# Joint attention's value products and three other pieces of a one-core fused model placed anew

## Chip, cores and metric

The kernel runs on one core of a Trainium2 chip. The metric is device time in microseconds (us) of one execution. The engines are TensorE (PE, with PEld for its weight loads), VectorE (DVE), ScalarE (ACT), GpSimd (POOL) and SyncE (SP, which issues DMAs); each works through its own list of instructions in order, and semaphores hold them back where data crosses from one to another.

## What is computed

16 sequences of 64 image tokens and 77 text tokens, 128 channels. Cut to what matters:

```python
img = noisy_tokenizer(patches)            # w = W + sigma * noise, two products, gate, W3, position
txt = embed(x_txt)                        # gather + position
for l in range(4):                        # text encoder, 8 heads of 16
    h = layer_norm(txt); q, k, v = h@Wq+bq, h@Wk+bk, h@Wv+bv
    txt = txt + causal_attention(q, k, v) @ Wo + bo
    txt = txt + gelu(layer_norm(txt)@W1+b1) @ W2 + b2
h = concat(img, layer_norm(txt))          # 141 tokens a sequence
x = layernorm(h); q, k, v, u = x@Wqkv.., x@Wu
mask = (band | glob) & causal             # no key beyond the 71st is ever allowed
h = h + (silu(attention(q, k, v, mask)) * u) @ Wout
x = layernorm(h)
gate = top3(sigmoid(x@gate_w) + bias)     # 16 experts, the 3 affinities normalised to sum 1
h = h + shared_swiglu(x) + sum_e gate[e] * swiglu_e(x)
```

Because of the mask the joint attention needs the keys and values of 71 positions a sequence only: the 64 image tokens and the first 7 text tokens (`K_JOINT` = 71, `S_IMG` = 64).

## The kernel before, in words

**Tiles.** Tokens lie in 18 tiles of 128: image tiles 0 to 7, text tiles 8 to 17 (the last with 80 rows). `x_tok` holds them by token, `hT`, `qT`, `kT`, `uT`, `ctxT` by channel. Text work goes in three groups of 4, 3 and 3 tiles (`TXT_GROUPS`), the joint projections in five (`ALL_GROUPS`: image 4 and 4, then the text groups), what follows the joint attention in six (`OUT_GROUPS`: image 4, text 4, image 2, text 3, image 2, text 3).

**Order.** Everything is written out by hand: each engine has its own block, and tables of numbers (`QK_ORDER`, `JOINT_ORDER`, `ROUTE_STEPS` and the like) say what comes when. There is no scheduler.

**Start.** GpSimd gathers the embedding rows (L822); VectorE adds the positions (L1516 to L1521), takes the layer-norm moments (L691, L701) and, when GpSimd has the inverse root (L717), normalises (L708). Behind all three groups VectorE prepares the tokenizer's noisy weights (L1534 to L1544) and the constant `pos_b` (L1546), then enters the loop over the layers.

**A text layer.** TensorE transposes the normalised groups (L723), multiplies q and k (L1220, L1222) and v (L1189, for the odd heads once more at other rows, L1200). The second batch of v products waits until VectorE has taken the second group's q (`pe.wait_ge(q_sb, l * NG + 2)`, L1184, taken at L1630). GpSimd spreads the keys of each sequence over a block-diagonal tile (`spread_keys`, L672, into four slots `k_exp`); before the second sequence it adds the output bias to all text tokens (L844) and waits for the keys of all groups. TensorE then goes through ten units of attention (scores L488 and L494, transposes of the probabilities L515, values L532).

**Joint projections.** `JOINT_ORDER` sets them for TensorE and ScalarE, and in part for VectorE. "T" transposes a group, "QKU" is its q, k and u products (L1352), "V" the values of four sequences: for each sequence one product for the 64 image keys (L1322) and one for the 7 text keys (L1325), then four for the odd heads (L1332). VectorE takes the values (L1732, L1736) and the q (L1700), ScalarE k and u (L1055, L1058). After the last, ScalarE copies the even heads' values (L991) and the keys of the 71 positions (L1064, L1065); only then does TensorE start on the scores.

**After the joint attention.** The first groups are projected, normalised and transposed, then routed on VectorE in stages (`routing(part, stage)`, L1807 on: add bias L1813, top 8 L1815, their places L1819, marks L1823, sums, gates). The experts run in 6 chunks of 3 tiles, 17 rounds each (shared expert, then 16), 102 rounds: TensorE makes two products in three passes each (L1416 to L1418) and, two rounds later, the down product (L1457 to L1460); ScalarE takes silu (L1144) and rounds the product (L1152), VectorE multiplies by the gate (L1868) and by the up product (L1874), GpSimd forms the rounding's rest (L945). In the first chunk the gates come from TensorE (L1447), later by DMA from DRAM into a ring in SBUF. The layer norm, logits (L1380) and routing of the last three groups lie inside rounds 8 to 29 (`STATS_STEPS`, `APPLY_STEPS`, `TURN_STEPS`, `LATE_LOGITS`, `ROUTE_STEPS`, `GATE_STEPS`). ScalarE's sigmoid there (L1099, round 19) needs another table than silu, and afterwards the silu table again (L1117).

Of the kernel before, what the change touches and what calls it, by code (L numbers as in the profile page):

```python
# [33 lines left out]
P = 128  # L34
# [42 lines left out]
ROUTE_TILES = [t for t0, nt in OUT_GROUPS for t in range(t0, t0 + nt)]  # L77
ROUTE_GROUPS = [(0, 1), (1, OUT_EARLY), (OUT_EARLY, NO)]
ROUTE_PARTS = [(sum(nt for _, nt in OUT_GROUPS[:a]), sum(nt for _, nt in OUT_GROUPS[:b])) for a, b in ROUTE_GROUPS]
LOGIT_BANKS, GATE_BANK = (6, 1, 4), 7  # L80
# [7 lines left out]
LATE_GATE_BANK = 5  # L88


STATS_STEPS = {8: 3, 9: 4, 10: 5}
APPLY_STEPS = {10: 3, 11: 4, 12: 5}
TURN_STEPS = {12: 3, 14: 4, 16: 5}
LATE_BANK, LATE_LOGITS = 7, 18
# [32 lines left out]
JOINT_ORDER = [("T", 0), ("T", 1), ("QKU", 0), ("QKU", 1), ("T", 2), ("T", 3), ("QKU", 2), ("V", 0), ("T", 4), ("V", 1),  # L127
               ("QKU", 3), ("V", 2), ("QKU", 4), ("V", 3)]
# [55 lines left out]
def expert_steps(step):  # L184

    for r in range(ROUNDS + LAG):
        step(r)

# [36 lines left out]
def build(nc, a, out):  # L225
    ctx = ExitStack()
    with ctx:
# [41 lines left out]
        with ExitStack() as tails:  # L269
# [32 lines left out]
                     after_probs[:, (k - in_ctx) * CHUNK:(k - in_ctx + 1) * CHUNK] for k in range(RING)]  # L302
        slots = qT[:].rearrange("p (k s t) -> p k s t", k=3, s=2)
# [69 lines left out]
        s_grow = [sem(f"s_grow{n}") for n in range(CHUNKS)]  # L373
        s_ring = [sem(f"s_ring{k}") for k in range(RING)]
# [373 lines left out]
        def _(sp):  # L748
# [50 lines left out]
            def store_chunk(n):  # L799

                sp.wait_ge(final_sb, n + 2)
                sp.dma_start(out[n * CHUNK:(n + 1) * CHUNK, :].rearrange("(t p) d -> p t d", p=P),
                             x_tok[:, n * CHUNK_TILES:(n + 1) * CHUNK_TILES, :]).then_inc(s_out, 16)
# [8 lines left out]
            sp.wait_ge(s_out, 16 * CHUNKS)  # L812
# [3 lines left out]
        def _(pool):  # L816
# [112 lines left out]
            def low_tokens(g):  # L929
# [3 lines left out]
                nc.gpsimd.tensor_tensor(h_lo[:, s], hT[:, s], h_hi[:, s].bitcast(F32),  # L933
# [5 lines left out]
            def low_part(r):  # L939
# [7 lines left out]
                if r in STATS_STEPS:  # L947
# [1057 lines left out]
```

## Time and profile before

| | |
|---|---|
| median of 3 runs | 602.75 us (601.5 to 602.8) |
| profiled execution | 603.5 us |
| its span, first to last instruction | 601.7 us |
| mean granted TensorE clock | 0.969 |
| share of the span: PE, PEld, DVE, ACT, POOL | 88%, 71%, 69%, 47%, 53% |
| chain that ended last, by engine | PE 67%, DVE 12%, POOL 8%, issue 8%, ACT 4% |

How to read it: the span is cut into a start (to about 45 us), four layers of 68.8 us each, the joint projections (306 to 346 us), the joint attention (to about 404 us), a passage to the experts (to about 422 us) and the 102 expert rounds. TensorE is busy for most of all this, so time is found where it stands still or is granted half its clock.

### The profile page before, as it was taken

To read this page: it belongs to the slowest core of one execution; us is meant where nothing else is said; L and a number is where in the kernel's file an instruction comes from. 1 tells how busy PE (TensorE), PEld (TensorE's weight loads), DVE (VectorE), ACT (ScalarE), POOL (GpSimd) and SP (SyncE) were. 2 spreads that over 40 slices of the span, in tenths; PEclk is the share of its full clock that TensorE was granted. 3 is DMA by queue.
4 is the path that set the end of the run, shared out by engine and by line. 5 is a ranking of instruction groups with operands and counts; after the bars stand their busy time and mean duration, and the time that the engine had idled before them with its cause. 6 is when DMAs were issued, how large, how long until landed. Compare 5 with 4: busy or idle time off the path is not lost.

```text
span 601.7 us, 13478 instructions
## 1 busy us (share of the span) xinstructions
PE 531.8 (88%) x4812; PEld 429.4 (71%) x4812; DVE 417.9 (69%) x1139; ACT 282.2 (47%) x548; POOL 321.1 (53%) x350
## 2 busy tenths in 40 slices
PE   0569999998999999999977899986998899999997
PEld 0247767686767767686643476665998699999996
DVE  3766867677677866677784368887885867676774
ACT  2215454344534453343621355763466465556563
POOL 6738144751559235760551345963565556666664
PEclk9979999999999999999997989997898999999998
DMA  8200001000100001000010001310042256465660
GB/s 258 87 2 15 3 6 49 13 0 0 29 24 13 0 4 48 0 0 0 0 52 1 1 1 54 91 31 1 0 85 66 79 124 138 111 137 119 134 132 20
DMA packets 23720, 29.01 MB, mean 48 GB/s; under 512 B 3777, under 2 KB 21729, under 8 KB 23554
## 3 DMA queue, kind: packets, MB, share of 16 engines
q1 hardware_dynamic: 21762, 26.37, 18.0%
q10 hardware_dynamic: 1600, 1.52, 0.8%
q0 software_dynamic: 320, 0.63, 0.3%
q8 instruction: 21, 0.34, 0.2%
q14 instruction: 17, 0.14, 0.1%
HBM read 27.21 MB, written 1.30 MB: 47 GB/s over the span
## 4 chain that ended last, share of the span: by engine, by line
PE 67%; DVE 12%; POOL 8%; issue 8%; ACT 4%; DMA 0%; POOLq 0%; DVEq 0%; ACTq 0%; SPq 0%
PE ps L488 7%; PE ps L1307 6%; PE ps L1417 5%; PE ps L1416 5%; PE ps L1418 5%; PE ps L532 4%; PE ps L515 4%; PE ps L1274 4%; PE ps L1460 3%; PE ps L1457 3%; PE ps L1458 2%; PE ps L506 2%; POOL k_exp L672 2%; PE ps L736 2%; POOL x_tok L844 2%
## 5 line engine op out<-in xcount | busy, mean ns | idle before, releaser
L945 POOL TENSOR_TENSOR hg_lo<-qT,hg_hi 128x384 fp32r<-128x384 f32 (+1 forms) x102 | 102.1, 1001 | 71.4 <-ACT hg_hi L1152 64.5
L672 POOL TENSOR_TENSOR k_exp<-kT,const 128x512 f32<-128x512 f32 x80 | 82.7, 1060 | 62.2 <-PE ps L494 22.3
L1144 ACT ACTIVATE qT<-ps 128x384 f32<-128x384 f32 (+1 forms) x102 | 49.3, 484 | 69.0 <-PE ps L1418 69.0
L1416 PE MATMUL ps<-h_hi,w_lo 128*128 128x384 f32 (+1 forms) x204 | 70.3, 345 | 0.3 <-POOL h_lo L933 0.2
L1417 PE MATMUL ps<-h_hi,w_hi 128*128 128x384 f32 (+1 forms) x204 | 68.9, 338 | 0.0
L1418 PE MATMUL ps<-h_lo,w_hi 128*128 128x384 f32 (+1 forms) x204 | 68.7, 337 | 0.0
L715 POOL TENSOR_TENSOR veps<-mv,eps_t 128x3 f32<-128x3 f32 (+2 forms) x36 | 7.3, 204 | 106.6 <-DVE mv L701 106.4
L604 ACT ACTIVATE probsT<-ps 128x512 f32<-128x512 f32 (+2 forms) x58 | 37.4, 645 | 55.6 <-PE ps L515 46.9
L642 DVE TENSOR_REDUCE neg_max<-ps 128x8 f32<-128x512 f32 (+2 forms) x58 | 40.8, 704 | 30.0 <-PE ps L494 22.2
L1874 DVE TENSOR_TENSOR qT<-qT,ps 128x384 f32<-128x384 f32 (+1 forms) x102 | 55.6, 545 | 6.0 <-ACT qT L1144 1.4
L488 PE MATMUL ps<-k_exp,qT 128*64 128x256 f32 x384 | 53.3, 399 | 4.8 <-POOL k_exp L672 2.8
L1868 DVE TENSOR_TENSOR qT<-qT,ctxT 128x384 f32<-128x384 f32 (+1 forms) x60 | 34.5, 576 | 30.5 <-ACT qT L1144 30.4
L1152 ACT ACTIVATE hg_hi<-qT 128x384 fp32r<-128x384 f32 (+1 forms) x102 | 52.3, 513 | 6.1 <-DVE qT L1874 5.9
L708 DVE TENSOR_SCALAR x_norm<-x_tok,mv,rstd 128x128 f32<-128x128 f32 x118 | 40.6, 416 | 17.8 <-POOL rstd L717 17.8
L723 PE MATMUL ps<-const,x_norm 128*128 128x128 f32 x120 | 21.3, 296 | 34.0 <-DVE x_norm L708 33.3
L609 ACT ACTIVATE probs<-probs 128x512 f32<-128x512 f32 (+2 forms) x58 | 37.2, 642 | 28.9 <-DVE probs L649 28.9
L723 PEld LDWEIGHTS ps<-const,x_norm 128*128 128x128 f32 x120 | 14.5, 149 | 42.9 <-issue 22.7
L649 DVE TENSOR_TENSOR probs<-ps,neg_max 128x512 f32<-128x512 f32 (+2 forms) x58 | 41.1, 708 | 2.0
L1416 PEld LDWEIGHTS ps<-h_hi,w_lo 128*128 128x128 f32 x204 | 39.1, 191 | 1.3 <-DVE qT L1874 0.9
L1274 PE MATMUL ps<-hT,w_t 128*128 128x384 f32 (+1 forms) x96 | 38.9, 530 | 0.2
L1417 PEld LDWEIGHTS ps<-h_hi,w_hi 128*128 128x128 f32 x204 | 39.0, 191 | 0.0
L1418 PEld LDWEIGHTS ps<-h_lo,w_hi 128*128 128x128 f32 x204 | 38.9, 191 | 0.0
(204 smaller groups left out, 1224.2 us busy)
## 6 DMA issues: line engine op xcount, KB each, us to landing
ctxT<-gate_rows SPq DMA_DIRECT2D x60, 192.0 KB, 3.2
probsT<-gate_rows SPq DMA_DIRECT2D x20, 192.0 KB, 3.4
w_stage<-in_w_exp SPq DMA_DIRECT2D x17, 192.0 KB, 2.6
w_t<-in_w SPq DMA_DIRECT2D x8, 256.0 KB, 2.7
out_tokens<-x_tok SPq DMA_DIRECT2D x6, 192.0 KB, 3.2
patches<-in_patches SPq DMA_DIRECT2D x1, 1024.0 KB, 9.7
w_qkv_t<-in_w_qkv SPq DMA_DIRECT2D x4, 192.0 KB, 2.4
row<-in_row SPq DMA_DIRECT2D x4, 192.0 KB, 3.3
```

The source lines that it names most:

```text
L488: nc.tensor.matmul(ps[k * MAIN:(k + 1) * MAIN, 2 * (i % 2) + half, 0:4 * MAIN], qT[:, u.qcols[k]:u.qcols[k] + MAIN], u.kslots[k][:, 4 * ha ...
L642: nc.vector.tensor_reduce(neg_max[0:u.nq, i % 2, :].rearrange("p (a h) -> p a h", a=2), scores_at(i, u).rearrange("p a (h k) -> p a h k", ...
L649: nc.vector.tensor_tensor(probs[0:u.nq, i % 2, :, 0:4 * u.nk].rearrange("p a (h k) -> p a h k", h=4), scores_at(i, u).rearrange("p a (h k) ...
L672: nc.gpsimd.tensor_tensor(kview(b), kT[:, col:col + MAIN].unsqueeze(1).broadcast_to([P, NH, MAIN]), head_mask.unsqueeze(2).broadcast_to([P ...
L945: nc.gpsimd.tensor_tensor(hg_lo[:, r % 2, 0:n], hg_t[:, r % 2, 0:n], hg_hi[:, r % 2, 0:n].bitcast(F32), ALU.subtract).then_inc(hglo_sb, 1)
L1144: nc.scalar.activation(silu_t[:, r % 2, 0:n], ps[:, r % 2, 0:n], ACT.Silu).then_inc(silu_sb, 1)
L1152: nc.scalar.activation(hg_hi[:, j % 2, 0:n], hg_t[:, j % 2, 0:n], ACT.Copy).then_inc(hghi_sb, 1)
L1274: nc.tensor.matmul(ps[:, HIDDEN_BANKS[j % 5], 0:nt * P], w_1_t[:, f * D:(f + 1) * D], hT[:, t0 * P:(t0 + nt) * P], start=True, stop=True). ...
L1416: nc.tensor.matmul(dst, w_lo[:, e, w * D:(w + 1) * D], x_hi, start=start, stop=False)
L1417: nc.tensor.matmul(dst, w_hi[:, e, w * D:(w + 1) * D], x_hi, start=False, stop=False)
L1418: return nc.tensor.matmul(dst, w_hi[:, e, w * D:(w + 1) * D], x_lo, start=False, stop=stop)
L1874: last = nc.vector.tensor_tensor(hg_t[:, r % 2, 0:n], factor[:, r % 2, 0:n], ps[:, 2 + r % 2, 0:n], ALU.mult)
```

## The change

Five things move; the sums that are computed stay the same.

1. **Start.** The preparation of the tokenizer's weights, with its two waits (`noise_ready`, and `s_tokin` for five DMAs, the patches among them), goes ahead of the text embedding on VectorE.
2. **Layers.** GpSimd's bias addition to all text tokens, with its waits for the normalised groups and for all keys, goes from before the second sequence's key spread to before the fifth's. ScalarE loads the table with Exp at the head of each layer by a one-element activation, and once more ahead of the joint stage.
3. **Joint projections.** A new `JOINT_ORDER`. A "V" step makes only the image keys' values (four products and four for the odd heads), and three of the four stand right behind the second QKU. A new step "X" makes the values of the 7 text keys of all 16 sequences (112 columns) in one product, after ScalarE has packed their columns (`h_text`). VectorE takes them into `v_text`, and 16 DMAs on SP's queue put them into rows 64 to 70 of `v_all`; TensorE waits for these (`s_vtext`) in step 4 of the attention. The key spread of the image keys waits only for the image groups' keys, the image part of `k_joint` and three of the four even-head copies go between the QKU evictions on ScalarE.
4. **Passage to the experts.** The first group's logits come before the second group's transpose, its sigmoid before the other groups' evictions, and the first routing's stages 0 to 3 before the last two additions to `x_tok`.
5. **Expert rounds.** Text tiles 8 to 11 go to chunks 2 and 3 ahead of image tiles 6 and 7 (`CHUNK_ORDER`). Routing is in four parts of 4, 2, 4 and 8 tiles instead of 4, 6 and 8; the places of a part are found in halves (the last part in quarters); the last part goes from rounds 20 to 26 to rounds 28 to 38, the sigmoid with its two table loads from round 19 to 26, the logits from round 18 (8 tiles at once) to 18, 22 and 24. Gates of chunk 3, 4 and 5 are transposed in rounds 40 to 42.

The diff, cut to its core:

```diff
-ROUTE_GROUPS = [(0, 1), (1, OUT_EARLY), (OUT_EARLY, NO)]
+ROUTE_GROUPS = [(0,), (2,), (1,), (3, 4, 5)]
+CHUNK_ORDER = [0, 1, 2, 3, 4, 5, 8, 9, 10, 11, 6, 7, 12, 13, 14, 15, 16, 17]
-ROUTE_STEPS = {**{r: [(1, r - 1)] for r in range(1, 8)}, **{r: [(2, r - 20)] for r in range(20, 27)}}
-GATE_STEPS = {9: 1, 10: 3, 27: 2, 28: 4, 29: 5}
+ROUTE_STEPS = {**{r: [(1, r - 1)] for r in range(1, 7)}, 7: [(1, 6), (1, 7)],
+               **{r: [(2, r - 16)] for r in range(16, 24)},
+               **{r: [(3, r - 28)] for r in range(28, 31)}, 31: [(3, 3)], 32: [(3, 4)], 33: [(3, 5)], 34: [(3, 6)],
+               35: [(3, 7)], 36: [(3, 8)], 37: [(3, 9)], 38: [(3, 10)]}
+GATE_STEPS = {8: 1, 25: 2, 40: 3, 41: 4, 42: 5}
+LATE_AFFINITY = 26
-JOINT_ORDER = [("T", 0), ("T", 1), ("QKU", 0), ("QKU", 1), ("T", 2), ("T", 3), ("QKU", 2), ("V", 0), ("T", 4), ("V", 1),
-               ("QKU", 3), ("V", 2), ("QKU", 4), ("V", 3)]
+JOINT_ORDER = [("T", 0), ("T", 1), ("QKU", 0), ("QKU", 1), ("V", 0), ("V", 1), ("V", 2), ("T", 2), ("QKU", 2), ("T", 3),
+               ("V", 3), ("QKU", 3), ("T", 4), ("X", 0), ("QKU", 4)]
+JOINT_T_BANKS, JOINT_V_BANKS, JOINT_X_BANK = (0, 1, 3, 4, 3), (1, 0, 2, 1), 1
...
             for e in range(E + 1):
+                if e == STAGE:
+                    sp.wait_ge(v_sb, LAYERS * 4 + 5)
+                    for b in range(B):
+                        sp.dma_start(v_all[S_IMG:K_JOINT, b, :], v_text[b * TXT_KEYS:(b + 1) * TXT_KEYS, :]
+                                     ).then_inc(s_vtext, 16)
...
-                    if b == 1:
+                    if b == 4:
                         pool.wait_ge(xn_ready, norm_no(l, NG))
...
-                    pool.wait_ge(k_sb, LAYERS * NG + NA)
+                    pool.wait_ge(k_sb, LAYERS * NG + NI)
...
+                nc.scalar.activation(table_carrier[:], eps_t[0:1, 0:1], ACT.Exp)
                 act.wait_ge(s_vec, l * 16 + 16)
...
+                if what == "X":
+                    act.wait_ge(hT_sb, base + NA)
+                    nc.scalar.activation(h_text, hT[:, T0:T0 + TXT_TOKENS].rearrange("p (b q) -> p b q", b=B)
+                                         [:, :, 0:TXT_KEYS], ACT.Copy).then_inc(htext_sb, 1)
...
+                if g < NA - 1 and g >= NI - 1:
+                    even_values(LAYERS * 4 + g - NI + 2, g - NI + 1)
...
+            def text_values_in(i):
+                if i == 4:
+                    pe.wait_ge(s_vtext, 16 * B)
...
             joint_q(1)
+            take_joint_values(0)
             joint_moments(2)
             norm_apply(dve, TXT_GROUPS[1], base + 2)
+            take_joint_values(1)
             norm_apply(dve, TXT_GROUPS[2], base + 3)
+            take_joint_values(2)
+            joint_q(2)
+            take_joint_values(3)
+            joint_q(3)
+            joint_q(4)
...
+            for stage in range(4):
+                routing(0, stage)
+            join_late(4)
+            join_late(5)
+            for stage in range(4, 8):
                 routing(0, stage)
```

How it moves the instructions, at three places (a row is the source line, the operation, out<-in and its size; `x4` is a count; of TensorE and VectorE the three names `jw`, `jrow`, `jvec` are the joint weights and biases). GpSimd in a text layer, before:

```order
L672 TENSOR_TENSOR k_exp<-kT,const 128x512
L842 ISA
L843 ISA
L844 TENSOR_TENSOR x_tok<-x_tok,row 128x1280
L847 REGISTER_ALU
L672 TENSOR_TENSOR k_exp<-kT,const 128x512 x3
```

and now:

```order
L708 TENSOR_TENSOR k_exp<-kT,const 128x512 x4
L884 ISA
L885 ISA
L886 TENSOR_TENSOR x_tok<-x_tok,row 128x1280
L889 REGISTER_ALU
```

Three key spreads have moved ahead of the bias addition (L844, now L886) and ahead of its waits, and follow the first without a wait between them.

TensorE in the joint projections, from the second QKU to the first text group's, before (one V step is shown of the four):

```order
L1352 MATMUL ps<-hT,jw 128x512 x6
L723 MATMUL ps<-const,x_norm 128x128 x7
L1352 MATMUL ps<-hT,jw 128x512 x3
L1322 MATMUL ps<-jw,hT 64x128
L1325 MATMUL ps<-jw,hT 7x128
...
L1332 MATMUL ps<-jw,hT 64x64 x4
L723 MATMUL ps<-const,x_norm 128x128 x3
```

and now the whole stage up to the last QKU:

```order
L1412 MATMUL ps<-hT,jw 128x512 x6
L1375 MATMUL ps<-jw,hT 64x128 x4
L1380 MATMUL ps<-jw,hT 64x64 x4
...
L759 MATMUL ps<-const,x_norm 128x128 x4
L1412 MATMUL ps<-hT,jw 128x512 x3
L759 MATMUL ps<-const,x_norm 128x128 x3
L1375 MATMUL ps<-jw,hT 64x128 x4
L1380 MATMUL ps<-jw,hT 64x64 x4
L1412 MATMUL ps<-hT,jw 128x384 x3
L759 MATMUL ps<-const,x_norm 128x128 x3
L1391 MATMUL ps<-jw,ctx_sb_t 112x128
L1412 MATMUL ps<-hT,jw 128x384 x3
```

The small products for 7 text keys have left every V step, three V steps stand ahead of the first text group's transpose, and one product for all text keys (L1391) stands ahead of the last QKU. The last V step no longer ends the stage.

VectorE in the same stage, now (before, all four pairs of evictions came behind the last normalisation):

```order
L1768 TENSOR_SCALAR qT<-ps,jvec 128x512
L1791 TENSOR_TENSOR v_all<-ps,jrow 64x512
L1795 TENSOR_TENSOR v_pair<-ps,jrow 64x16x16
L1768 TENSOR_SCALAR qT<-ps,jvec 128x384 x2
L1816 TENSOR_TENSOR place<-ps,jrow 112x128
```

The last two rows are the stage's new end on VectorE: q of the last two groups, then the text keys' values.

## Rows read from the trace of the kernel before

**Rows 1.** The page's busy time, share of the span and instructions of each engine.

```profile
PE 531.8 (88%) x4812; PEld 429.4 (71%) x4812; DVE 417.9 (69%) x1139; ACT 282.2 (47%) x548; POOL 321.1 (53%) x350
```

**Rows 2.** Busy time by stretch: its length, then PE, PEld, DVE, ACT, POOL, clock.

```profile
500.00:560.00 60.00, 60.00 (x348) 59.93 (x348) 41.99 (x79) 35.27 (x78) 38.26 (x39) 1.00 0.59 127
```

**Rows 3.** Timeline of the start: start, us, engine, line, [idle before <-releaser].

```profile
8.33 0.45 SPq L763 DMA_DIRECT2D patches<-in_patches  x1
13.94 0.69 DVE L1516 TENSOR_TENSOR x_tok<-x_tok,x_norm 128x512 f32<-128x512 f32 x1 [1.79 <-DMA x_norm<-in_pos]
15.68 0.28 DVE L701 BATCH_NORM_AGGREGATE mv<-stats 128x2 f32<-128x6 f32 x3
17.77 1.05 POOL L717 TENSOR_TENSOR rstd<-veps,half_t 128x4 f32<-128x4 f32 x1
18.85 1.12 DVE L708 TENSOR_SCALAR x_norm<-x_tok,mv,rstd 128x128 f32<-128x128 f32 x4 [2.90 <-POOL rstd L717]
27.03 3.91 DVE L1537 SCALAR_TENSOR_TENSOR tok_sw<-tok_sw,noise 128x128 f32<-128x128 f32 x2
33.05 0.75 DVE L1630 TENSOR_SCALAR qT<-ps,vec 128x512 f32<-128x512 f32 x1 [0.40 <-DVE pos_b L1546]
34.98 1.99 PE L1189 MATMUL ps<-w_qkv_t,hT 128*77 128x128 f32 x8 [6.16 <-DVE qT L1630]
```

**Rows 4.** Page, DMA issues: KB, us from issue to landing.

```profile
patches<-in_patches SPq DMA_DIRECT2D x1, 1024.0 KB, 9.7
```

**Rows 5.** Timeline of the third layer's head.

```profile
165.28 1.28 ACT L1003 ACT_TABLE_LOAD   x1 [2.55 <-DMA vec<-in_vec]
167.04 0.78 ACT L1003 ACTIVATE hT<-ps,vec 128x512 f32<-128x512 f32 x1 [0.49 <-PE ps L723]
170.81 1.04 POOL L672 TENSOR_TENSOR k_exp<-kT,const 128x512 f32<-128x512 f32 x1
170.88 1.57 DVE L708 TENSOR_SCALAR x_norm<-x_tok,mv,rstd 128x128 f32<-128x128 f32 x3 [0.51 <-POOL rstd L717]
174.28 1.10 PE L1189 MATMUL ps<-w_qkv_t,hT 128*77 128x128 f32 x8 [0.66 <-DVE qT L1630]
181.76 1.08 PE L488 MATMUL ps<-k_exp,qT 128*64 128x256 f32 x8 [0.70 <-POOL k_exp L672]
```

**Rows 6.** Timeline, GpSimd and VectorE at work together before the experts.

```profile
405.88 1.67 POOL L894 TENSOR_TENSOR uT<-uT,ctxT 128x256 f32<-128x256 f32 x2
405.94 2.20 DVE L708 TENSOR_SCALAR x_norm<-x_tok,mv,rstd 128x128 f32<-128x128 f32 x4 [0.50 <-POOL rstd L717]
```

**Rows 7.** Timeline of the joint projections.

```profile
317.73 0.66 PE L723 MATMUL ps<-const,x_norm 128*128 128x128 f32 x4 [3.31 <-DVE x_norm L708]
320.76 5.14 PE L1352 MATMUL ps<-hT,jw 128*128 128x512 f32 x6
325.83 0.43 PE L1322 MATMUL ps<-jw,hT 128*64 128x128 f32 x2
328.54 0.68 PE L1332 MATMUL ps<-jw,hT 128*64 128x64 f32 x8
343.34 0.69 DVE L1732 TENSOR_TENSOR v_all<-ps,jrow 71x512 f32<-71x512 f32 x1 [3.38 <-PE ps L1325]
345.87 1.41 PE L488 MATMUL ps<-k_exp,qT 128*64 128x256 f32 x6 [1.96 <-ACT k_joint L1065]
...
358.64 0.72 PE L543 MATMUL ps<-probsT,v_all 71*32 71x28 f32 x62
```

**Rows 8.** Timeline of the passage to the experts.

```profile
414.60 3.20 POOL L933 TENSOR_TENSOR h_lo<-hT,h_hi 128x512 fp32r<-128x512 f32 x3 [4.44 <-ACT h_hi L1105]
420.39 0.51 PE L1407 MATMUL ps<-const,gates 128*32 128x128 f32 x3 [2.09 <-DVE gates L1846]
```

**Rows 9.** Timeline inside the expert rounds, and one stretch of them.

```profile
461.45 0.55 PE L1479 MATMUL ps<-const,oT_t 128*128 128x128 f32 x3 [1.84 <-ACT oT_t L1168]
467.45 0.87 DVE L1868 TENSOR_TENSOR qT<-qT,ctxT 128x384 f32<-128x384 f32 x1
```

More of the change, by code:

```diff
@@ L187, in expert_steps, with chunk_runs, split_cols @@
         step(r)
+def chunk_runs(n):
+    runs = []
+    for t in CHUNK_ORDER[n * CHUNK_TILES:(n + 1) * CHUNK_TILES]:
+        if runs and sum(runs[-1]) == t:
+            runs[-1] = (runs[-1][0], runs[-1][1] + 1)
+        else:
+            runs.append((t, 1))
+    return runs
+def split_cols(g):
+    at = CHUNK_ORDER.index(OUT_GROUPS[g][0])
+    return slice(at * P, (at + OUT_GROUPS[g][1]) * P)
 def columns(r):
@@ L811, in _ @@
             store_chunk(CHUNKS - 1)
-            sp.wait_ge(s_out, 16 * CHUNKS)
+            sp.wait_ge(s_out, 16 * sum(len(chunk_runs(n)) for n in range(CHUNKS)))
         @block.gpsimd
@@ L1046, in _ @@
             base = LAYERS * 2 * NG
+            nc.scalar.activation(table_carrier[:], eps_t[0:1, 0:1], ACT.Exp)
             act.wait_ge(s_joint, 48)
@@ L1372, in transpose_early, with logits @@
                     norm_transpose(pe, OUT_GROUPS[0], base + NG + 1, OUT_BANKS[0])
-            attend_pe(pe, joint_units(), Passed(LAYERS), ALL_SPARE, project_joint, added_joint, after=transpose_early)
-            def logits(part):
-                r0, r1 = ROUTE_PARTS[part]
-                for r in range(r0, r1):
-                    t = ROUTE_TILES[r]
+            attend_pe(pe, joint_units(), Passed(LAYERS), ALL_SPARE, project_joint, added_joint, text_values_in,
+                      transpose_early)
+            def logits(g):
+                part = [g in gs for gs in ROUTE_GROUPS].index(True)
+                pe.wait_ge(hT_sb, hbase + NA + g + 1)
+                for t in range(OUT_GROUPS[g][0], sum(OUT_GROUPS[g])):
+                    r = ROUTE_TILES.index(t)
                     last = nc.tensor.matmul(ps[:, LOGIT_BANKS[part], r * E:(r + 1) * E], hT[:, t * P:(t + 1) * P],
@@ L1810, in routing @@
                 m, nt = slice(r0, r1), r1 - r0
-                if stage == 0:
-                    dve.wait_ge(aff_sb, part + 1)
-                    link(nc.vector.tensor_tensor(route[:, m], aff[:, m], row_of(jrow[:, JR_EB:JR_EB + E], nt), ALU.add))
-                    for r in range(r0, r1):
-                        last = nc.vector.max(top8[:, r, :], route[:, r, :])
-                    link(last)
-                if stage == 1:
-                    for r in range(r0, r1):
-                        last = nc.vector.max_index(place[:, r, :], top8[:, r, :], route[:, r, :])
-                    link(last)
@@ L1821, in routing @@
-                if stage == 2:
-                    for k in range(3):
-                        last = nc.vector.tensor_tensor(
-                            (route, route2, route3)[k][:, m], row_of(const[:, C_IOTA:C_IOTA + E], nt),
-                            place[:, m, k:k + 1].broadcast_to([P, nt, E]), ALU.is_equal)
-                    link(last)
+                half = slice(r0, r0 + nt // 2), slice(r0 + nt // 2, r1)
+                if part == 3:
+                    stage -= 4
+                    if stage <= -3:
+                        if stage == -4:
+                            dve.wait_ge(aff_sb, part + 1)
+                            routing_add(m, nt)
+                        else:
+                            routing_top(m)
+                        return
+                    if stage <= 1:
+                        q = r0 + 2 * (stage + 2)
+                        routing_place(slice(q, q + 2))
+                        return
+                    stage += 1
+                elif stage == 0:
+                    dve.wait_ge(aff_sb, part + 1)
+                    routing_add(m, nt)
+                    routing_top(m)
+                elif stage <= 2:
+                    routing_place(half[stage - 1])
@@ L1839, in routing @@
                     if part == 0:
[L1840 to L1849 removed]
+                        link(routing_gates(m, nt))
```

272 lines of the change are left out of this document (160 added, 112 removed).

## Prediction

> **What bounds the kernel now.** I read the busy shares first, then the busy time by stretch, then the timeline of each place that the change touches, with the releaser behind every idle time. TensorE is busy for 531.8 of 601.7 us [rows 1], and in the middle of the expert rounds for 60.00 of 60.00 at full clock [rows 2]. No edit removes much of TensorE's work, so what can be won lies where it waits or has half its clock. In the start it stands still for 6.16 us until VectorE has taken q, since VectorE is busy with the tokenizer's weights, one pair of products taking 3.91 [rows 3]. In each layer it waits 0.66 for the second q and 0.70 for a key spread [rows 5]. In the joint projections it waits 3.31 for the first text group's normalisation; a group of six products then takes 5.14, and 1.96 pass before the scores [rows 7]. Ahead of the experts it waits 2.09 for the first gates [rows 8], and inside them 1.84 behind ScalarE's tables [rows 9].
>
> **The sum is made against the profiled execution, 603.5 us**, which lies 0.75 above the median of the three runs, 602.75. A run of this kernel can be told from no change by about 0.2%, 1.2 us.
>
> **Start.** The preparation now waits for the patches, which land at 8.33 + 9.7 = 18.03 [rows 3, 4]. It takes some 2.5 us with GpSimd idle: four products at 0.28 as the normalisations of that size (1.12 for four), two tiny ones, two whole-tile operations like L1516's 0.69 [rows 3]. So the embedding starts at 20.6 instead of 13.94; its moments end 2.0 later (13.94 to 15.96 before), the root takes 1.4 (L717's 1.05 and its first half), and the first group is normalised from 24.05, not 18.85: 5.2 later [rows 3]. Everything to the third normalisation slides by 5.2, and ends near 32.0. What stood behind it, the preparation, is gone, so q is taken at about 32.4 instead of 33.05, and TensorE goes on at 34.2 instead of 34.98. The gain is small there, but the pause before it shrinks from 6.16 to about 1, so v and odd v should run at full clock: 1.10 [rows 5] instead of 1.99 [rows 3] for eight, the same again for the odd ones, -1.8 by estimate. With 0.8 for the start and half of the wait of 0.70 that the next part explains: **-3.0**. Ends: 0 if the clock falls all the same and the patches land a microsecond later, -5.
>
> **Layers 2 to 4.** Three spreads ahead of the bias addition have the keys of sequences 1 to 3 ready in time, so the wait of 0.70 for a spread goes: -0.7. But the same GpSimd instructions now fall on VectorE's third normalisation. Today one spread (170.81, 1.04) falls on it, and its three instructions take 1.57 [rows 5]; free ones take 0.28 each [rows 3]. Where GpSimd goes from one instruction straight to the next, VectorE gets one done for each: two of GpSimd's in 1.67 made four normalisations take 2.20 instead of 1.12 [rows 6]. The spreads need no wait between them, so the second and third normalisation should each wait for one more spread: the group ends 1.5 later, near 173.95. The first and second q come behind it on VectorE, the second value product waits for the second q (it waits 0.66 already), and TensorE's order is fixed: +1.6 on the path. Net +0.9 for each of three layers, **+2.7**. Ends: -2.1 (no waiting) and +8 (with the clock, below). The bias addition itself stays hidden: behind it GpSimd waits for the last group's keys, which come later still. The Exp table ahead of each layer gives nothing: today's load ends at 166.56 and the activation behind it starts at 167.04, when the transposes are done [rows 5].
>
> The Trainium skill, SBUF — State Buffer, Who interferes with whom, says that of a VectorE operation in a two-port mode and a GpSimd one, whichever starts first has the shared ports for its whole length and the other is blocked. The rows agree. If VectorE's next instruction came first between two spreads, that rule would leave the layers at -2.1; in rows 6 GpSimd's second came first. The skill's page ScalarE: Activation LUTs, What ACT_TABLE_LOAD costs, puts a drain of 1.38 us behind each load's 1.28. By that the early load would save about 0.9 a layer; here 167.04 less 165.28 is 1.76, so this trace does not bear it out and the sum has 0.
>
> **Joint projections.** A V step took 2.71 for 16 instructions of image and text keys (325.83 to 328.54) and 0.6 for the odd heads [rows 7]; with the image keys alone I take 1.05, as eight value instructions take 1.10 [rows 5], so 1.65. Three go into the pause from 314.42 to 317.73 and beyond it, to 319.4, and keep the clock up. Then: transpose and eviction to 320.7; QKU at full clock 2.6 (half of 5.14) to 323.3; transpose and fourth V step to 325.4. The next QKU waits for q of the first text group. VectorE: 317.6 when the first group is normalised, q 0.75 [rows 3], two V steps' evictions at 1.1 (0.69 [rows 7] and about 0.4), moments 1.05 and a normalisation 0.85; the third normalisation lies under the image keys' spreads, which may now start there, 2.5; third V step 1.1, q 0.75: 326.85. QKU of 3 tiles 2.2, to 329.05. ScalarE's list (u, even heads, transpose, packing, 0.3 to 0.6 each) lets the X product go at 331.1; then 2.2 of QKU and u, even heads, k_joint, 1.4: scores at about 335.1 instead of 345.87. **-10.7**. Ends: -12.5 with none of the waits on VectorE, -5 if the clock falls in the three new pauses of about 1.4. The 16 DMAs are issued from 333.3 at some 0.4 each, and land by about 342; the values are wanted in step 4, by a product that starts 12.8 after the first scores today (358.64 less 345.87 [rows 7]), so near 347.9: hidden by some 5 us. The weights queued behind them on SP are needed later still. ScalarE's table load of 1.28 after the k_joint copies was beside TensorE and VectorE, so moving it gives 0.
>
> **Passage.** The first group's logits come ahead of a transpose, and four routing stages ahead of two additions; by the order of the lists that is worth some 3.5. Against that, GpSimd's h_lo (3.20 for three [rows 8]) starts earlier, as its first input is there sooner, and falls on the third normalisation and on the small VectorE operations with both inputs in SBUF. I put the gates at 418.5, TensorE's transpose of them starting at 420.39 today [rows 8]: **-1.9**. Ends 0 and -3.5.
>
> **Expert rounds.** A round takes 1.57 (60 us for 348 instructions, nine a round, is 1.55 [rows 2]). The two table loads and a sigmoid, 3.1 us of ScalarE, still fall on a working pipeline, now in round 26 with a gate eviction beside them, and without eight tiles of logits in front: +0.5. Routing pieces: from chunk 2 on the gate product has both inputs in SBUF and is held by hg_lo: 0.87 instead of 0.56 at 467.45 [rows 9]. VectorE has about 0.4 of slack a round. The halves and quarters of the place search fit; top-8 of eight tiles (0.7), the marks and the sums don't. Less per piece, but 19 rounds with pieces of parts 2 and 3 in place of 7: +0.5. The gates of chunks 1 and 3 are no longer turned back to back: -0.4. **+0.6**, ends -5 and +6. Stores and final additions: one more of each, covered, 0.
>
> **Sum**: -3.0 + 2.7 - 10.7 - 1.9 + 0.6 = -12.3, so 591.2 against the profiled 603.5, and about 591 in the terms of the median (590.5 rounded up).
>
> **Rivals.**
> - *The clock falls in the layers.* The pause before the second value product grows from 0.66 to about 2.1 with the transposes between; pauses of 1.84 and more led to half clock [rows 3, 7 to 9], one of 0.70 never [rows 5]. Price 1.8 a layer (as in the start), 5.4: 596.5. Chance 0.18.
> - *VectorE slips between the spreads* (VectorE first between two of them): layers -2.1, so 586.4. For it: start order decides; against: rows 6. Chance 0.12.
> - *The joint stage gives half*, because ScalarE's list or the clock sets it: 596.5. Chance 0.08.
> - *The expert stalls vanish*: 586. Chance 0.09. *They grow by half*: 597. Chance 0.08.
> - *Slower than before*: each of the 19 routing rounds pushes the gate product under hg_lo. A displaced round costs about 1.25; 19 of them 23.7, less some 5 of this kind paid today, is +18.7 in place of the 0.5 above: 609.4. It decides from 14 displaced rounds on (12.3 and 5 over 1.25). Against it: pieces of 0.3 fit the slack. Chance 0.03.
> - *The v_text DMAs come late* and TensorE waits in step 4: +3, 594. Chance 0.03.
>
> **Numbers.** The forecast, 587 to 595, has the rest, 0.39. The range 584 to 598.5 takes in all but the slow case and tails of the others. Faster by over 0.2% 0.95, within 0.02, slower 0.03.
>
> **What would show it.** Right: first text transposes near 25, TensorE's pause before the second v about 1; x_norm of three about 3 us in layers 2 to 4 and a first-q pause of about 2 there; no pause over 1 between the second QKU and the first text transpose; scores 10 us earlier against the layers' end; s_vtext without a wait. Wrong: layers shorter than 68.8, joint stage gaining under 6, or rounds 28 to 38 above 2.5 each.

## The result, and the profile after

The changed kernel takes **598.65 us** (median of 11 runs, 596.19 to 599.95) where the kernel before took 602.8 in the same series (601.15 to 604.21): ratio **0.9925**, 95% interval 0.9912 to 0.9939. That is faster, but by 4 us and not by the forecast 12, and the time lies at the upper edge of the range, just outside it. The profiled executions, 599.28 and 603.5, are apart by the same 4.2 (spans 597.5 and 601.7), so the two traces can be set against each other stretch by stretch. Each boundary is the start of a TensorE instruction that both kernels have.

| stretch | before | after | difference | forecast |
|---|---|---|---|---|
| start to the first scores | 42.17 | 47.01 | +4.8 | -3.0 |
| three steps between first scores, layer to layer | 206.4 | 211.8 | +5.4 | +2.7 |
| fourth layer's scores to the joint scores | 97.3 | 85.5 | -11.8 | -10.7 |
| joint scores to the transpose of the first gates | 74.5 | 71.4 | -3.1 | -1.9 |
| on to TensorE's last instruction | 178.2 | 178.6 | +0.4 | +0.6 |
| sum with the tail (3.1 in both) | 601.7 | 597.5 | -4.2 | -12.3 |

So two rows carry the miss: the start is 7.8 worse than forecast, the layers 2.7 worse, and the rest is 2.5 better.

The busy times of the changed kernel by stretch (length, then PE, PEld, DVE, ACT, POOL with instructions, clock, DMA share, GB/s) show where TensorE stood still; in the layers the clock column tells two of three apart. The 1.00 of the first row is no reading before 40.18 us: the trace's clock record begins there, and time without a record counts as 1.00:

```profile
0.00:47.00 47.00, 13.73 (x74) 9.65 (x75) 20.28 (x64) 9.52 (x15) 24.24 (x31) 1.00 0.34 110
47.00:118.00 71.00, 66.33 (x718) 50.23 (x717) 50.63 (x146) 31.15 (x53) 34.62 (x38) 0.98 0.06 16
118.00:189.00 71.00, 66.33 (x718) 50.10 (x716) 50.58 (x146) 31.16 (x53) 34.59 (x38) 0.98 0.05 14
189.00:258.80 69.80, 65.12 (x725) 49.27 (x723) 50.96 (x146) 31.16 (x53) 34.62 (x38) 1.00 0.05 14
...
317.30:344.30 27.00, 20.01 (x106) 11.09 (x107) 20.16 (x54) 10.95 (x21) 14.27 (x16) 0.94 0.06 20
344.30:415.70 71.40, 63.57 (x818) 48.50 (x818) 58.57 (x154) 42.41 (x90) 44.09 (x46) 0.95 0.14 38
415.70:597.50 181.80, 170.41 (x982) 162.14 (x982) 133.35 (x313) 100.91 (x224) 108.56 (x111) 1.00 0.42 95
```

**Start.** The timeline of the changed kernel, where [rows 3] had a pause of 6.16 before the second value product:

```profile
20.48 0.69 DVE L1592 TENSOR_TENSOR tok_w<-tok_w,tok_sw 128x512 f32<-128x512 f32 x1
21.09 0.68 DVE L1597 TENSOR_TENSOR x_tok<-x_tok,x_norm 128x512 f32<-128x512 f32 x1
24.61 1.11 DVE L744 TENSOR_SCALAR x_norm<-x_tok,mv,rstd 128x128 f32<-128x128 f32 x4 [1.51 <-POOL rstd L753]
25.87 1.09 PE L759 MATMUL ps<-const,x_norm 128*128 128x128 f32 x4 [25.87 <-DVE x_norm L744]
...
30.06 1.92 POOL L874 MEMSET v_pair<- 128x2176 f32 x1
32.14 1.28 ACT L1050 ACT_TABLE_LOAD   x1 [21.95 <-POOL v_pair L874]
33.44 0.20 ACT L1050 ACTIVATE table_carrier<-eps_t 1x1 f32<-1x1 f32 x1
33.55 0.76 ACT L1045 ACTIVATE hT<-ps,vec 128x512 f32<-128x512 f32 x1
34.35 2.08 PE L1270 MATMUL ps<-hT,w_qkv_t 128*128 128x512 f32 x2 [7.40 <-ACT hT L1045]
```

VectorE does what was forecast: embedding at 21.09 (20.6 forecast), first normalisation at 24.61 (24.05). But the transposes end at 26.95 and their eviction on ScalarE starts at 33.55. ScalarE has a new wait ahead of its layer loop, for all five of GpSimd's memsets. The fifth, of v_pair, stands behind the three roots of the normalisations, and these hang on the embedding that was just moved back. Neither the list of changes nor the diff cut to its core, both ahead of the prediction, has this wait; the whole diff has it as `+ act.wait_ge(s_zero, 5)`, L1048 of the changed kernel. The pause of 6.16 is gone, and one of 7.40 has taken its place, earlier. The table load is 33.44 less 32.14, so the activation follows within 0.02 us of its end: no drain of 1.38 as the Trainium skill's page ScalarE: Activation LUTs, What ACT_TABLE_LOAD costs, has it; the trace does not agree in this place either.

**Layers.** The third layer's head after the change, against [rows 5]:

```profile
177.45 4.06 POOL L708 TENSOR_TENSOR k_exp<-kT,const 128x512 f32<-128x512 f32 x4
177.52 3.06 DVE L744 TENSOR_SCALAR x_norm<-x_tok,mv,rstd 128x128 f32<-128x128 f32 x3 [0.51 <-POOL rstd L753]
...
180.64 0.55 PE L759 MATMUL ps<-const,x_norm 128*128 128x128 f32 x3 [0.71 <-DVE x_norm L744]
...
182.42 1.10 PE L1239 MATMUL ps<-w_qkv_t,hT 128*77 128x128 f32 x8 [1.23 <-DVE qT L1698]
183.45 1.92 PE L1250 MATMUL ps<-w_qkv_t,hT 128*64 128x64 f32 x16
```

Three normalisations take 3.06 instead of 1.57: four spreads of 1.01 run over them, and VectorE gets one instruction done for each. That is as forecast. The fourth layer pays this alone: its step is 69.55, 0.77 more than 68.78. The second and third (steps of 71.08 and 71.12) pay 1.5 more: the granted clock is at half (1.2 GHz) from 111.86 to 115.27 and from 183.54 to 186.95, just behind the pauses of 0.71 and 1.23, and the sixteen odd products take 1.92 there, not 1.15. The changed kernel's eleven times lie in two groups, 596.2 to 596.9 (five) and 598.7 to 600.0 (six), about 3 us apart. Two such falls would cost as much, but the record speaks against them as the difference: the profiled execution, of the slower group, has a mean granted clock of 0.985, and the quicker ones have 0.985 to 0.988; e5_prep_back was profiled in one of its three quicker executions, and that one has two such falls; and e4_before_table, with layers of 68.8 in its profile, has two groups as well, 599.2 to 599.5 and 602.1 to 604.1. What separates the groups stays open.

**Joint projections.** Against [rows 7]:

```profile
327.48 0.66 PE L759 MATMUL ps<-const,x_norm 128*128 128x128 f32 x4 [0.46 <-DVE x_norm L744]
329.66 4.54 PE L1412 MATMUL ps<-hT,jw 128*128 128x512 f32 x6 [1.52 <-ACT hT L1043]
331.38 4.05 POOL L708 TENSOR_TENSOR k_exp<-kT,const 128x512 f32<-128x512 f32 x4
332.14 2.36 DVE L744 TENSOR_SCALAR x_norm<-x_tok,mv,rstd 128x128 f32<-128x128 f32 x3
336.61 2.17 PE L1412 MATMUL ps<-hT,jw 128*128 128x384 f32 x6 [0.98 <-DVE qT L1768]
340.56 0.44 PE L1391 MATMUL ps<-jw,ctx_sb_t 128*112 128x128 f32 x2 [1.45 <-ACT ctx_sb_t L1099]
342.53 3.06 SPq L825 DMA_DIRECT2D v_all<-place  x4
344.30 1.05 PE L524 MATMUL ps<-k_exp,qT 128*64 128x256 f32 x7 [1.37 <-ACT k_joint L1116]
...
353.68 0.69 SPq L825 DMA_DIRECT2D v_all<-place  x1
355.53 0.42 PEld L551 LDWEIGHTS ps<-const,probs 128*128 128x128 f32 x4 [0.20 <-DMA v_all<-place]
```

The pause of 3.31 is filled by the values of the image keys (0.46 is left), and one product of the text values (L1391) stands where sixteen small ones stood, four in each V step. From the first joint product (317.35) to the scores it is 26.9 us, 38.3 before. The group of six products at 329.66 runs at half clock (330.31 to 333.72) and takes 4.54, not 2.84 as in e8_joint_alone, but the next group waits for VectorE's q all the same: the pause before it is 0.98 here and 2.68 there, and it starts 19.3 and 19.2 us after the first joint product. TensorE's products do not pause before those of step 4 that read the text values: the DMAs are hidden, but by next to nothing. The sixteen are issued about 0.7 us apart, not 0.4 as forecast, the last at 353.68, and the weight loads of step 4 wait 0.20 for them, until 355.53, where the prediction had some 5 us to spare.

**Passage and experts.** Against [rows 8, 9]:

```profile
415.74 0.50 PE L1474 MATMUL ps<-const,gates 128*32 128x128 f32 x3 [0.17 <-DVE gates L1969]
...
467.05 1.28 ACT L1150 ACT_TABLE_LOAD   x1
468.34 0.28 ACT L1150 ACTIVATE kT<-ps 128x128 f32<-128x128 f32 x1
468.63 1.28 ACT L1168 ACT_TABLE_LOAD   x1
470.96 0.44 PE L1525 MATMUL ps<-hg_hi,w_lo 128*128 128x384 f32 x1 [1.59 <-ACT hg_hi L1202]
```

The wait for the gates is 0.17 where it was 2.09. In the rounds, by the starts of each round's first product, rounds 0 to 16 take 33.0 us instead of 35.3, rounds 17 to 29 take 29.1 instead of 31.9, and rounds 30 to 43 take 27.5 instead of 22.4. What moved is the gates of the late chunks (rounds 27 to 29 took 2.83, 2.46 and 2.46; now rounds 40 to 42 take 2.89, 2.42 and 2.41) and one round of 3.15, the 37th. The round with both table loads takes 4.16.

### The profile page after: what moved, and what is told of

It reads as the page before. It is cut to its first block, busy times and chain, and to the rows that moved or that the text cites. A ratio compares the mean times of both kernels' runs of the same rounds, so it can differ in the third digit from the quotient of the medians.

```text
span 597.5 us, 13465 instructions
## 1 busy us (share of the span) xinstructions
PE 520.8 (87%) x4782; PEld 423.7 (71%) x4782; DVE 427.3 (72%) x1152; ACT 284.4 (48%) x555; POOL 321.9 (54%) x350
## 4 chain that ended last, share of the span: by engine, by line
PE 65%; DVE 16%; issue 7%; POOL 4%; ACT 4%; DMA 2%; SPq 1%; POOLq 0%; DVEq 0%; ACTq 0%
PE ps L524 6%; PE ps L1357 6%; PE ps L1483 5%; PE ps L1484 5%; PE ps L1485 5%; PE ps L568 4%; PE ps L551 4%; PE ps L1324 4%; DVE x_norm L744 3%; PE ps L1528 3%; PE ps L1525 2%; PE ps L1526 2%; PE ps L542 2%; POOL hg_lo L987 2%; DVE stats L727 2%
## 5 line engine op out<-in xcount | busy, mean ns | idle before, releaser
L744 DVE TENSOR_SCALAR x_norm<-x_tok,mv,rstd 128x128 f32<-128x128 f32 x118 | 50.3, 497 | 16.4 <-POOL rstd L753 16.4
L1997 DVE TENSOR_TENSOR qT<-qT,ctxT 128x384 f32<-128x384 f32 (+1 forms) x60 | 36.6, 610 | 23.8 <-ACT qT L1194 22.3
L759 PEld LDWEIGHTS ps<-const,x_norm 128*128 128x128 f32 x120 | 14.3, 149 | 47.6 <-issue 29.1
L1528 PE MATMUL ps<-hg_lo,w_hi 128*128 128x384 f32 (+1 forms) x102 | 35.5, 348 | 4.7 <-POOL hg_lo L987 4.6
L1357 PEld LDWEIGHTS ps<-w_t,gelu_t 128*128 128x128 f32 x320 | 37.3, 192 | 2.1
```

What stands on the lines that cost most here:

```text
L744: last = nc.vector.tensor_scalar(x_norm[:, t, :], x_tok[:, t, :], mv[:, t, 0:1], rstd[:, t:t + 1], ALU.subtract, ALU.mult)
L1357: last = nc.tensor.matmul(ps[:, W2_BANKS[f], t * P:(t + 1) * P], gelu_t[:, f % 2, k, t * P:(t + 1) * P], w_2_t[:, k, :], start=(k == 0), s ...
L1528: nc.tensor.matmul(down, wh, hg_lo[:, j % 2, 0:n], start=False, stop=(ej == E - 1)).then_inc(d_psum, 1)
```

## The experiments

Each kernel was run with the kernel before on the same chip. The last column is the start of the first scores (before 42.17, changed kernel 47.01).

| kernel | median us | ratio to before | 95% interval | first scores |
|---|---|---|---|---|
| e1_wait_3 | 593.71 | 0.9844 | 0.9818 to 0.9870 | 40.00 |
| e2_before_bias_4 | 608.43 | 1.0096 | 1.0070 to 1.0122 | 44.71 |
| e3_spreads_wait | 593.82 | 0.9853 | 0.9828 to 0.9878 | 46.10 |
| e5_prep_back | 594.47 | 0.9856 | 0.9828 to 0.9884 | 40.90 |
| e4_before_table | 600.83 | 0.9959 | 0.9939 to 0.9978 | 41.65 |
| e8_joint_alone | 593.48 | 0.9830 | 0.9810 to 0.9851 | 42.49 |
| e10_prep_alone | 599.55 | 0.9947 | 0.9930 to 0.9965 | 40.56 |
| e9_experts_alone | 602.69 | 0.9988 | 0.9976 to 1.0000 | 42.18 |
| e6_best | 583.23 | 0.9665 | 0.9640 to 0.9690 | 35.00 |
| e7_best_joint | 578.99 | 0.9598 | 0.9579 to 0.9617 | 35.00 |

**The start: whose wait is it?** First the wait itself, made shorter (it is only needed for the constant that the small activation reads):

```
-            act.wait_ge(s_zero, 5)
+            act.wait_ge(s_zero, 3)
```

> Edit: ScalarE's new wait ahead of the layer loop is for the third of GpSimd's memsets (constants, done near 17.3 us) instead of the fifth (v_pair, done at 32.0 us). Theory (the start lost its gain to this wait): the first hT eviction follows the first four transposes, near 27.0 instead of 33.55, the first q product starts near 27.8 instead of 34.35, the first scores near 40.3 to 41.8 instead of 47.01, and the kernel takes 5.2 to 6.7 us less than the changed kernel: about 592.5. Rival (the start is late because VectorE embeds 5.8 us later, and ScalarE's wait only lies beside that): first scores at 46 or later and less than 1.5 us gained.

Measured: first q product at 27.66, first scores at 40.00, 7.0 earlier than in the changed kernel; 593.71. The ratio fell by 0.8 points, 4.9 us, a little less than expected. So the wait is what cost the start. Not all of the 7.0 reached the end. In this trace the layers gain another 1.5, with one fall of the clock (244.2 to 247.6) instead of two, but the joint projections take 29.4 instead of 26.9 and the next stretch 72.8 instead of 71.4, with half clock from 329.5 to 336.3, from 394.3 to 397.7 and from 401.2 to 411.4.

Then the other half of the pair, VectorE's preparation, put back behind the normalisations while the wait stays (the block of `tok_sw`, `tok_bn` and `tok_w` moves as a whole):

> Edit: the changed kernel with the tokenizer preparation on VectorE put back behind the three normalisations; ScalarE's wait for the v_pair memset stays. Theory (in the start ScalarE's wait is what decides, and it hangs on the normalisation roots ahead of the memset on GpSimd): the memset ends near 26.2 instead of 32.0, first q product near 28.5, VectorE's preparation lies beside it, first scores near 42.4 instead of 47.0: 4.6 us less than the changed kernel. Rival (VectorE's preparation costs the same wherever it stands): within 1 us of the changed kernel.

Measured: first q product at 28.41, first scores at 40.90, 594.47. The same pause of 7.40 is there, only 5.9 earlier. The scores gain 6.1 where 4.6 was expected, the ratio 0.7 points, 4.2 us.

Then each half alone on the kernel before. The wait with its tables:

```
+            act.wait_ge(s_zero, 5)
             with act.Fori(0, LAYERS) as l:
+                nc.scalar.activation(table_carrier[:], eps_t[0:1, 0:1], ACT.Exp)
```

> Edit: the kernel before with ScalarE's wait for the v_pair memset ahead of the layer loop and the Exp table at each layer's head, and nothing else. Theory (the wait costs little while VectorE's preparation is late as well, and the 5 to 7 us arose from wait and earlier preparation together): the memset ends at 26.2, the first q product starts near 28.4 instead of 22.07, the pause of 6.16 before the second value product shrinks to under 1, q is still taken near 33.05, and first scores come between 40 and 42.2; layers stay 68.8. The time is 0 to 2 us under that of the kernel before. Rival (the wait costs its 6.3 us by itself): first scores near 48, 6 us slower.

```profile
24.38 1.92 POOL L832 MEMSET v_pair<- 128x2176 f32 x1
26.47 1.28 ACT L1008 ACT_TABLE_LOAD   x1 [16.47 <-POOL v_pair L832]
28.68 2.08 PE L1222 MATMUL ps<-hT,w_qkv_t 128*128 128x512 f32 x2 [7.40 <-ACT hT L1003]
30.79 0.75 DVE L1632 TENSOR_SCALAR qT<-ps,vec 128x512 f32<-128x512 f32 x1 [1.36 <-PE ps L1222]
```

Measured: 600.83, slightly faster than before; first scores at 41.65, layers 68.78 as before. TensorE's pause moves from behind the first products to ahead of them, and VectorE's preparation lies in it, at full speed: q is taken at 30.79, earlier than the 33.05 that I expected, since the eight instructions no longer meet GpSimd's bias addition (that was what made one pair take 3.91 in [rows 3]). By the ratio it is 2.5 us faster, where 0 to 2 was expected.

And the preparation in front, alone:

> Edit: the kernel before with VectorE's tokenizer preparation ahead of the embedding and nothing else, ScalarE without a wait ahead of the loop. Theory (the prediction's step for the start was right apart from the overlooked wait): first q product near 27.7, no pause over 1 before the second value product, first scores between 39 and 41 instead of 42.17; 1 to 3 us faster than the kernel before. Rival (the later embedding costs more than the vanished pause gives): first scores at 42 or later, no faster than the kernel before.

```profile
27.15 0.78 ACT L1003 ACTIVATE hT<-ps,vec 128x512 f32<-128x512 f32 x1 [10.52 <-PE ps L723]
27.98 2.07 PE L1220 MATMUL ps<-hT,w_qkv_t 128*128 128x512 f32 x2 [0.87 <-ACT hT L1003]
33.17 0.75 DVE L1630 TENSOR_SCALAR qT<-ps,vec 128x512 f32<-128x512 f32 x1 [0.40 <-DVE pos_b L1546]
35.09 1.10 PE L1189 MATMUL ps<-w_qkv_t,hT 128*77 128x128 f32 x8 [0.17 <-DVE qT L1630]
```

Measured: 599.55, first scores at 40.56. By the ratio that is 3.2 us, a little over the expected 1 to 3; 1.6 of it is the start. My step for the start was right in its mechanism (pause 6.16 to 0.17, the value products at full clock in 1.10) and too large in two of its three terms. The full clock gives 1.7 from the second value product to the first scores (5.5 us instead of 7.2; forecast 1.8). The 0.8 for an earlier q came to nothing: q is taken at 33.17, not 32.4, and TensorE goes on at 35.09, not 34.2, since the first group is normalised at 24.76, not 24.05. And half of the spread wait of 0.70 does not belong here: this kernel still has the wait, and it lies behind the first scores (44.18 in the kernel before). The two halves give -0.5 and -1.6 on the first scores alone, and +3.9 together in e3_spreads_wait (+4.8 in the changed kernel, with the spreads moved as well): the wait costs little while the memset comes early and something else is waited for anyway.

**The layers.** The bias addition behind four spreads, alone on the kernel before:

```
-                    if b == 1:
+                    if b == 4:
                         pool.wait_ge(xn_ready, norm_no(l, NG))
```

> Edit: the kernel before, with the one number changed that puts GpSimd's bias addition behind the spreads of four sequences instead of one. Theory (three back-to-back spreads hold VectorE's third normalisation): each of layers 2 to 4 takes 0.8 us more, and in some of them the longer pause before the second value product lets the clock fall for another 1.5 us: 2.4 to 7 us slower than the kernel before, pauses of about 1.2 before that product. Rival (VectorE slips between the spreads and the key wait of 0.70 goes): 2.1 us faster, layers of 68.1 us.

Measured: 608.43, 5 us slower. The three steps are 71.16, 69.55 and 71.08, with pauses of 1.23 before each second value product and the clock at half from 110.2 and from 250.2. The start loses 2.5 too: the pause before the second value product is 7.52. And the wait put back in its old place in the changed kernel, with the bias still behind:

```
+                    if b == 1:
+                        pool.wait_ge(xn_ready, norm_no(l, NG))
                     if b == 4:
-                        pool.wait_ge(xn_ready, norm_no(l, NG))
```

> Edit: the changed kernel, but GpSimd waits for the third normalisation before the second spread, as it did in the kernel before, and adds the bias behind the fourth. Theory (contention of spreads and normalisation made the layers long): no pause over 0.8 before the second value product and no clock fall in the layers, nor the wait of 0.70 for a spread; a layer takes 68.1 us instead of 71.1, so the kernel takes about 7.5 us less than the changed one: 591. Rival (the layers are long for another reason, the Exp table ahead of each layer among them): layers stay at 70.4 or more, gain under 2 us.

```profile
173.57 1.04 POOL L708 TENSOR_TENSOR k_exp<-kT,const 128x512 f32<-128x512 f32 x1
173.64 1.57 DVE L744 TENSOR_SCALAR x_norm<-x_tok,mv,rstd 128x128 f32<-128x128 f32 x3 [0.51 <-POOL rstd L753]
175.29 3.06 POOL L708 TENSOR_TENSOR k_exp<-kT,const 128x512 f32<-128x512 f32 x3 [0.67 <-DVE x_norm L744]
177.05 1.10 PE L1240 MATMUL ps<-w_qkv_t,hT 128*77 128x128 f32 x8 [0.67 <-DVE qT L1699]
```

Measured: layers of 68.08 three times, no pause over 0.85 and no half clock in them; the wait of 0.70 for a spread is gone, as forecast. In the profile 7.5 of the steps is gained and 0.9 in the start; the ratio fell by 0.7 points, 4.8 us by the medians. The joint projections took 28.4 here, not 26.9: the pause before the third group of products was 2.68.

**The joint projections, alone** on the kernel before (their order, eviction, spreads and DMAs as changed, nothing else):

> Edit: the kernel before with the new joint projections alone (order of the steps, image keys of the values ahead, text values of all batches in one product with the DMAs behind it, image spreads from the second key step on). Theory (that part is worth what its stretch of the trace shows, 38.3 us falling to 26.9): first joint scores 9 to 11.5 us earlier against the last layer, 9 to 11.5 us faster in all, no wait for the text values' DMAs. Rival (part of the gain comes back in the attention units behind, since the DMAs or the values are late): under 7 us.

Measured: 38.3 became 26.9 in the profiled execution, and 593.48 against 603.5: 10.0 us. Its five runs spread from 589.69 to 593.94. This part alone gains more than the whole change does.

**Passage and experts, alone**:

> Edit: the kernel before with the new passage and expert rounds alone (order of the tiles in the chunks, four routing parts in smaller pieces, gates, late tiles and the last sigmoid placed anew, stores by runs of tiles). Theory (the prediction's two terms, -1.9 for the passage and +0.6 for the rounds): from the last attention unit to the first down product 3 to 4 us less, the rounds up to 2 us more, 1.3 to 2.6 us faster in all, and a round with the two table loads (26 to 28) of about 4 us where the kernel before pays them in rounds 18 to 20. Rival (the passage gained only by where the clock fell, so nothing is left when the joint projections are as before): within 0.6 us of the kernel before.

Measured: 602.69, ratio 0.9988: under what can be told from no change. The interval, 0 to 1.4 us faster, does not decide between the rival's 0.6 at most and the prediction's 1.3. In the trace the passage gives -0.7 (last context transpose to the gates, 16.56 to 15.83), and from there to TensorE's last instruction it costs 0.8 (178.2 to 179.0). In the changed kernel the same passage takes 14.44. But the three differ in clock: it is at half for 10.2 of the 16.56 us before, for nearly all of the 15.83 in e9_experts_alone (404.0 to 421.1) and for 6.8 of the 14.44. The old passage itself takes 16.6 in three profiles, but 15.1 in e8_joint_alone and 14.9 in e2_before_bias_4; the new one takes 14.4 to 15.8. What the order alone is worth is not separated from the clock by these runs.

**Putting it together.** The changed kernel with the shorter wait, the spreads' wait, and a semaphore of its own for the patches, so that VectorE's preparation does not wait for a transfer that it never reads:

```
-            sp.dma_start(patches[...], a["patches"]).then_inc(s_tokin, 16)
+            sp.dma_start(patches[...], a["patches"]).then_inc(s_patches, 16)
-            dve.wait_ge(s_tokin, 16 * 5)
+            dve.wait_ge(s_tokin, 16 * 4)
```

> Edit: the changed kernel with ScalarE waiting for the third memset, GpSimd's spreads 1 to 3 behind the third normalisation, and the patches on a semaphore of their own, for which TensorE alone waits, so that VectorE's preparation starts when its own inputs are there, near 12.6 us. Theory: embedding near 15.2, first q product near 22.2, first scores near 34.6 instead of 47.01, layers 68.1 instead of 71.1; 581 to 584 us. Rival (the gains of the start and the layers overlap or the clock falls take them back): 588 or more.

Measured: 583.23; first q product at 22.67, first scores at 35.00, layers 68.07. Everything as expected. Last, the same contention looked for in the joint projections:

```
                 if b == 0:
                     pool.wait_ge(k_sb, LAYERS * NG + NI)
+                    pool.wait_ge(xn_ready, base + NG)
```

> Edit: as e6_best, and in the joint projections GpSimd's first four spreads wait for the last text group's normalisation. Theory (the same contention as in the layers: three normalisations take 2.36 under the four spreads there, and q of the first text group, for which the third QKU waits 2.68, stands behind them): the normalisation takes 0.83, that pause shrinks by 1.5, the joint projections are 1.5 to 3 us shorter than in e6_best. Rival (other steps of VectorE set that wait): within 0.5 us of e6_best.

```profile
12.61 0.42 DVE L1586 TENSOR_TENSOR noise<-noise_root,noise_sign 128x262 f32<-128x262 f32 x1
15.11 0.68 DVE L1601 TENSOR_TENSOR x_tok<-x_tok,x_norm 128x512 f32<-128x512 f32 x1
18.17 1.28 ACT L1053 ACT_TABLE_LOAD   x1 [7.84 <-POOL half_t L870]
22.67 2.07 PE L1273 MATMUL ps<-hT,w_qkv_t 128*128 128x512 f32 x2 [0.87 <-ACT hT L1048]
...
312.56 0.86 DVE L745 TENSOR_SCALAR x_norm<-x_tok,mv,rstd 128x128 f32<-128x128 f32 x3
313.57 4.04 POOL L709 TENSOR_TENSOR k_exp<-kT,const 128x512 f32<-128x512 f32 x4 [1.74 <-DVE x_norm L745]
315.52 2.17 PE L1416 MATMUL ps<-hT,jw 128*128 128x384 f32 x6 [1.18 <-DVE qT L1772]
```

Measured: **578.99**, ratio 0.9598 (0.9579 to 0.9617), 24.5 us under the kernel before and the fastest of all. The normalisation takes 0.86 instead of 2.36, the joint projections 25.4 instead of 26.9. By the medians it is 4.2 faster than e6_best; 1.5 is the work, and the passage, with the clock at half for 6.8 us instead of 17.1, is another 1.4 shorter. The rest is not settled by one trace each.

## Why the prediction was wrong

- **The step that failed is the start's**: "Everything to the third normalisation slides by 5.2 ... so q is taken at about 32.4 instead of 33.05, and TensorE goes on at 34.2 instead of 34.98." Forecast -3.0, measured +4.8. I followed VectorE, which came out within 0.6 us, and left out ScalarE: the diff adds a wait ahead of its loop, and I priced the table that it guards ("gives nothing", true: e3_spreads_wait has the table, and its layers are 0.70 shorter than before, which is the spread wait alone) but not the wait, nor who is queued behind it. e1_wait_3 shows 7.0 of this on the first scores, e10_prep_alone that the step's direction holds without it, at -1.6: of its three terms only the full clock came out as sized.
- **Layers**: the mechanism was right (+0.9 forecast, +0.77 measured, 3.06 for the three normalisations where the forecast was about 3), and the rival on the clock came true in part: two falls of 1.5 in the profiled execution, priced at 1.8 in each of three, behind two pauses of 0.71 and 1.23 where one of about 2.1 was priced. e2_before_bias_4 and e3_spreads_wait show both parts, made and removed.
- **Contention**: the Trainium skill, SBUF — State Buffer, Who interferes with whom, gives the shared ports to whoever starts first, for its whole length. In each place here GpSimd, going from one spread straight to the next, held VectorE for about one spread per instruction: the trace agrees, and the second reading, that VectorE would slip in between, is ruled out by 3.06 for three.
- **Joint projections**: -10.7 forecast. The stretch gave -11.3, e8_joint_alone 10.0 by its median. The first pause is filled as forecast. The other 0.5 of the row's -11.8 lies ahead of them, in the fourth layer, whose spread wait of 0.70 is gone. The clock did fall in one of the new pauses, but behind VectorE's list it cost nothing; the DMAs are hidden with no margin where 5 us were counted. One more miss is inside: I gave the third normalisation 2.5 under the spreads (2.36), and did not ask whether it could be spared; e7_best_joint spares it.
- **Passage and rounds**: -1.3 forecast; -1.7 measured in the changed kernel from the last context transpose to TensorE's last instruction (194.8 to 193.1), and 0.7, with an interval from 0 to 1.4, alone. The rounds' +0.6 was +0.4 (+0.8 alone); the passage's -1.9 was -2.1, but -0.7 alone, with more of it at half clock, so its nearness to the forecast may be luck. Another 1.0 of the row's -3.1 lies in the attention units: before, the clock fell at 346.1, and now it doesn't; e10_prep_alone, with the old code and without that fall, has the same 57.0 us there. The slower rival (19 displaced rounds, +18.7) did not come: of the 19 rounds with routing pieces five take over 2.4.

With the measured start in its place the sum would have been -12.3 + 7.8 = -4.5, so 599.0 against 603.5: the other rows' errors (+2.7 and -2.5) cancel by chance.

## What to carry to other kernels

A new wait is to be priced by what it waits for, all the way back, and not by what it protects: here a tiny activation that reads a constant ready at 17.3 us waited for the last memset of a queue that had just been moved back by 5.7. When two edits touch the same stretch, follow every engine through it with both applied; alone each was worth a gain, together they cost 3.9, and 4.8 with the spreads moved as well. And where GpSimd runs a train of instructions with nothing between them, keep it behind the VectorE instructions that TensorE is about to wait for: one wait on GpSimd was worth 1.5 to 3 us a layer here, and 1.5 in the joint projections.

## What the hardware showed that I had not expected

- The first products of the program run at half speed. Two q products of 128 by 512 took 2.08 behind the pause of 7.40, but 2.07 in the kernel before, in e10_prep_alone and in e7_best_joint behind 0.87, and 1.13 in the layers; so the long pause is not what makes them slow. The clock column does not show it: the trace's clock record begins at 40.18 us in the changed kernel and at 25.20 in the kernel before, and full speed is reached there (eight value products take 1.83 from 38.57 and 1.04 from 41.85). Ahead of its first entry only durations tell.
- The granted clock fell behind the pauses of 0.71 and 1.23 in some layers and not in others with the same pauses, in the same execution (second and third, not fourth, in the changed kernel and e5_prep_back; second and fourth in e2_before_bias_4; only the fourth in e1_wait_3). Each fall lasted 3.41 us and cost 1.5. Pauses of 0.57 to 0.72 alone were never followed by one in the layers.
- Single traces carry a clock of their own, so the gains of parts do not add up. The time at half clock in the passage to the first expert rounds was 6.8 us in the changed kernel and 17.1 in e9_experts_alone and e6_best, whose passage is the same, and the mean granted clock of e6_best's five executions went from 0.976 to 0.988. That an earlier end of one part moves the later falls is likely, but not shown.
